# Graph network kernel: 60 instead of 55 of 202 edge groups sorted by source, fp32 products for their units, two VectorE operations on ScalarE

**Profiler page.** How to read it: one execution, slowest core, us unless ns; L and a number is a source line. 1 busy time by engine, 2 the same in 40 slices (tenths; PEclk the granted TensorE clock), 3 DMA queues, 4 the chain that set the end, 5 groups by cost and what they waited for, 6 DMA issues and landing times.

```text
span 3488.7 us, 52142 instructions
## 1 busy us (share of the span) xinstructions
PE 2350.9 (67%) x18382; PEld 1685.8 (48%) x18382; DVE 1557.9 (45%) x3122; ACT 992.8 (28%) x2195; POOL 1813.7 (52%) x1853
## 2 busy tenths in 40 slices
PE   3999999788888862465666656565656666565443
PEld 2555555444444432354555545454545555454443
DVE  6799998334443332233433333333333433342333
ACT  4677777000000012122222222222222222222222
POOL 5356664554555547455454554545455454546553
PEclk9999999888988875677777767777777777776565
DMA  6657777659555512322222222222222222221111
GB/s 228 190 195 241 220 215 213 166 173 194 177 177 177 177 43 65 81 43 48 47 49 48 48 44 46 44 47 49 48 43 49 46 49 47 44 47 46 37 38 36
DMA packets 478170, 346.43 MB, mean 99 GB/s; under 512 B 357844, under 2 KB 428687, under 8 KB 474253
## 3 DMA queue, kind: packets, MB, share of 16 engines
q1 hardware_dynamic: 367443, 272.49, 27.7%
q0 software_dynamic: 54240, 57.23, 7.5%
q10 hardware_dynamic: 56250, 13.52, 1.9%
HBM read 200.58 MB, written 142.39 MB: 98 GB/s over the span
## 4 chain that ended last, share of the span: by engine, by line
PE 38%; another core or an unknown queue 22%; issue 21%; DVE 10%; ACT 4%; DMA 3%; SPq 2%; DVEq 1%; POOL 0%; ACTq 0%; POOLq 0%
PE agg_ps L1513 5%; PE u_ps L1644 4%; PE cnt_ps L1605 4%; PE agg_ps L1654 4%; PE cnt_ps L1384 3%; DVE arena L1836 3%; PE u_ps L1640 2%; PE agg_ps L1613 2%; PE agg_ps L1390 2%; PE agg_ps L1391 2%; PE t_ps L1597 2%; PE v_ps L1630 1%; DMA overlapping_rows<-A_sb 1%; DVEq L2153 1%
## 5 line engine op out<-in xcount | busy, mean ns | idle before, releaser
L976 POOL DMA_INDIRECT A_sb<-source_terms,src_cur x1172 | 1123.2, 958 | 1015.8 <-ACT src_cur L1183 681.4
L927 POOL DMA_INDIRECT sorted_edges<-pm_row,pm_to x440 | 478.9, 1089 | 333.5 <-DVE pm_to L1942 210.3
L1644 PE MATMUL u_ps<-arena 128*128 128x64 bf16 x3399 | 234.2, 210 | 323.8 <-issue 323.2
L1836 DVE TENSOR_TENSOR arena<-iota_code,arena 128x2048 f16<-128x2048 f16 (+1 forms) x392 | 435.9, 1184 | 29.9 <-PE cnt_ps L1384 26.6
L1513 PE MATMUL agg_ps<-A_sb,arena 128*128 128x448 f16 x1911 | 414.6, 369 | 45.5 <-issue 42.4
L1071 ACT ACTIVATE A_sb<-cnt_ps 128x392 f32 (+1 forms) x784 | 386.8, 499 | 148.5 <-PE cnt_ps L1384 96.0
L1644 PEld LDWEIGHTS u_ps<-arena 128*128 128x128 bf16 x3399 | 191.2, 110 | 362.8 <-issue 354.4
L2155 DVE TENSOR_TENSOR A_sb<-A_sb,agg_ps 65x48 f32 (+1 forms) x290 | 77.8, 268 | 615.0 <-remote 468.6
L1218 ACT ACTIVATE A_sb<-u_ps 128x256 f32<-128x256 f32 x143 | 55.1, 385 | 898.0 <-remote 509.2
L1513 PEld LDWEIGHTS agg_ps<-A_sb,arena 128*128 128x128 bf16 x1911 | 189.7, 101 | 242.9 <-issue 99.3
L1605 PE MATMUL cnt_ps<-Wedge,A_sb 128*128 128x128 f32 x1172 | 240.4, 362 | 98.1 <-issue 91.0
(11 more groups left out here) (302 smaller groups left out, 3385.6 us busy)
## 6 DMA issues: line engine op xcount, KB each, us to landing
counts_matrix<-A_sb SPq DMA_DIRECT2D x14, 5488.0 KB
A_sb<-counts_matrix SPq DMA_DIRECT2D x12, 5488.0 KB
arena<-in_edge_attr_dram SPq DMA_DIRECT2D x96, 256.0 KB
sorted_edges<-zrow SPq DMA_DIRECT2D x11, 1716.0 KB
A_sb<-source_terms,src_cur POOLq DMA_INDIRECT x1172
arena<-sorted_edges SPq DMA_DIRECT2D x143, 128.0 KB
overlapping_rows<-A_sb SPq DMA_DIRECT2D x1, 13056.0 KB, 39.5
A_sb<-in_edge_attr_dram SPq DMA_DIRECT2D x50, 256.0 KB
```

The lines of the kernel that those rows point to most:

```text
L927: pool.indirect_dma_start(out=sorted_d, out_offset=bass.IndirectOffsetOnAxis(ap=pm_to[:, k, j:j + 1], axis=0), in_=pm_row[:, k, j, :], in_ ...
L976: pool.indirect_dma_start(out=gath[k][:, j * F:(j + 1) * F], out_offset=None, in_=p_d, in_offset=bass.IndirectOffsetOnAxis(ap=src_cur[k][: ...
L1644: ins = pe.matmul(u_ps[:, j * F:(j + 1) * F], lane_p[u % 2][:, a, j * P:(j + 1) * P], P3[:, 2 * b + a, part, :], start=False, stop=(part = ...
L1836: ins = dve.tensor_tensor(hot_rows[:, slots], iota_code[:, 0:n, :].unsqueeze(1).to_broadcast([P, AT_ONCE * SUB // 2, n, 2]), turned[:, bas ...
```

**Old kernel.**

- median of 3 runs: 3483.36 us (3467.33 to 3493.13)
- profiled execution: 3490.46 us, span 3488.7 us
- PE, PEld busy: 2350.9 us (67%), 1685.8 us (48%)
- DVE, ACT, POOL busy: 1557.9 (45%), 992.8 (28%), 1813.7 us (52%)
- granted TensorE clock: 0.786 of full speed on average

**Task.**

```python
def reference(x, src, dst, edge_attr, ...):          # N = 6250 nodes, E = 206250 edges sorted by dst, 64 features
    h = relu(mean_dst(x[src]) @ Wl1 + bl1 + x @ Wr1)                 # 6250 x 128
    h = relu(mean_dst(h[src]) @ Wl2 + bl2 + h @ Wr2)
    x = layernorm(x + h @ Wout + bout)
    m = selu(concat(x[src], edge_attr) @ W1a + b1a) @ W1b + b1b      # one row for each edge
    h = concat(x, mean_dst(m), u)
    return layernorm(x + selu(h @ W2a + b2a) @ W2b + b2b)
```

**Change tried.**

- A twelfth range of five groups is sorted: 60 groups in units and 142 in slots. Stage 1 sorts 15 groups, with two groups in blocks 4, 6, 8, 10 and 12; stage 2 sorts 45 as before. The slots with unit steps end at 116 instead of 121.
- The units' p[src]: the lane masks are fp32 and multiply the fp32 rows of p once, where bf16 masks multiplied three bf16 parts; the splitting of p at the start of the last stage is gone.
- The mean of layer 1 (sums times inverse count) and the spans' shift by one are made by ScalarE; VectorE's remaining operations of the layer are placed later in the block.

```diff
-NR = 11
+NR = 12
-IN_STAGE1 = 10
+TWO_SORTS = (4, 6, 8, 10, 12)
+IN_STAGE1 = 10 + len(TWO_SORTS)
-PLACE_AT = 16
-SLOT_AT = 32
+PLACE_AT = (16, 32)
+SLOT_AT = (32, 48)
-LAST_STEP = 121
+LAST_STEP = NEGC - 26
...
-        lane_p = [edge_buf1(2 * UT * P // 2).bitcast(BF16).rearrange("p (a n) -> p a n", a=2) for _ in range(2)]
+        lane_p = [edge_buf1(2 * UT * P).rearrange("p (a n) -> p a n", a=2) for _ in range(2)]
...
         def sorted_in(s):
-            return [s - FIRST_SORT] if FIRST_SORT <= s < FIRST_SORT + IN_STAGE1 else []
+            if not FIRST_SORT <= s < NSB - 1:
+                return []
+            first = s - FIRST_SORT + sum(t < s for t in TWO_SORTS)
+            return [first, first + 1] if s in TWO_SORTS else [first]
...
-            sp.wait_ge(p_split, P_SPLIT + 5)
...
+            def lanes_above(m):
+                act.wait_ge(win_in, m * (16 * SETS) + 16 * WROWS)
+                act.wait_ge(win_turned, m + 1)
+                act.activation(rel[:, 0].rearrange("p i (r c) -> p i r c", c=ROW), win[:, :, :, 0:ROW], ACT.Copy, bias=1.0).then_inc(rel_ready, 1)
+
+            def mean_terms(m):
+                act.wait_ge(layer_dve, m * 4 + 3)
+                act.wait_ge(uv_ready, m + 1)
+                for c in range(NCH):
+                    ins = act.activation(ht[:, c, :], u_ps[0:CH, c * H:(c + 1) * H], ACT.Copy, scale=inv_c[:, c:c + 1])
+                ins.then_inc(layer_dve, 1)
...
                 else:
-                    move_counts(s, half, 0, turned)
+                    move_counts(s, half, 0, 1)
+                    if s < NSB - 1:
+                        lanes_above(s + 1)
+                    mean_terms(s - 2)
+                    move_counts(s, half, 1, turned)
...
-            def split_p(part):
-                act.wait_ge(p_split, P_SPLIT + 2 * part) if part else act.wait_ge(p_back, P_BACK + 16)
-                act.activation(P3[:, :, part, :], p_rows, ACT.Copy).then_inc(p_split, 1)
...
-                    if k == PLACE_AT:
-                        for q in sorted_in(s):
+                    for q, at in zip(sorted_in(s), PLACE_AT):
+                        if k == at:
                             place_group(q)
...
                     for a in range(2 if 2 * b + 1 < SRC_BLOCKS else 1):
-                        for part in range(3):
-                            ins = pe.matmul(u_ps[:, j * F:(j + 1) * F], lane_p[u % 2][:, a, j * P:(j + 1) * P], P3[:, 2 * b + a, part, :],
-                                            start=False, stop=(part == 2), skip_group_check=True)
+                        ins = pe.matmul(u_ps[:, j * F:(j + 1) * F], lane_p[u % 2][:, a, j * P:(j + 1) * P], p_rows[:, 2 * b + a, :],
+                                        start=False, stop=True, skip_group_check=True)
...
                 if not known or s >= 2:
-                    layer(s - 2)
+                    inverse_counts(s - 2)
...
-                for q in sorted_in(s):
+                for q, at in zip(sorted_in(s), SLOT_AT):
                     sort_group(q)
-                    make_hot(s, half, begun, SLOT_AT)
-                    begun = SLOT_AT
+                    make_hot(s, half, begun, at)
+                    begun = at
+                    if at == SLOT_AT[0]:
+                        own_terms(s - 2)
                     slot_group(q)
...
+            def own_terms(m):
+                dve.wait_ge(layer_dve, m * 4 + 4)
+                if m > 0:
+                    dve.wait_ge(h_relu, m)
+                dve.tensor_tensor(hv[:, :, :], ht[:, :, :], grid(v_ps, H), ALU.add).then_inc(h_ready, 1)
...
-            def split_p(part):
-                dve.wait_ge(p_split, P_SPLIT + 2 * part + 1)
-                dve.tensor_tensor(p_rows, p_rows, P3[:, :, part, :], ALU.subtract).then_inc(p_split, 1)
```

More of the change, by code:

```diff
@@ L337, in build @@
         assert at[0] * 4 <= 4 * SRC_BLOCKS * SBN
-        P3 = edge_buf1(SRC_BLOCKS * 3 * F // 2).bitcast(BF16).rearrange("p (b a f) -> p b a f", a=3, f=F)
-        p_at = at1[0]
         p_rows = edge_buf1(SRC_BLOCKS * F).rearrange("p (b f) -> p b f", f=F)
-        at1[0] = p_at
         attr_p = [edge_buf1(UT * F) for _ in range(UNIT_RING)]
@@ L481, in build @@
         rows_back, ROWS_BACK = wide_out, 16
-        p_split, P_SPLIT = parts_in, 48
         unit_in, UNIT_IN = [rows_ready, win_turned, rel_ready], [NSB, NSB + 1, (SETS + 1) * NSB + 1]
@@ L535, in placed @@
         def placed(q):
-            return cnt_ps[q % 2][:, 0:NCELL] if IN_STAGE1 <= q < SOONER else t_ps[:, SBN:SBN + NCELL]
+            return cnt_ps[(q - IN_STAGE1) % 2][:, 0:NCELL] if IN_STAGE1 <= q < SOONER else t_ps[:, SBN:SBN + NCELL]
         def sorted_in(s):
-            return [s - FIRST_SORT] if FIRST_SORT <= s < FIRST_SORT + IN_STAGE1 else []
+            if not FIRST_SORT <= s < NSB - 1:
+                return []
+            first = s - FIRST_SORT + sum(t < s for t in TWO_SORTS)
+            return [first, first + 1] if s in TWO_SORTS else [first]
         def fin_stage(h, stage):
@@ L602, in superblock @@
                     store_h(s - 2, half)
-                    load_group(s - 2)
+                    for q in sorted_in(s + 1):
+                        load_group(q)
+                if s == NSB - 2:
+                    load_group(IN_STAGE1)
                 if s == NSB - 1:
-                    for q in range(s - 1, IN_STAGE1 + PRING):
+                    for q in range(IN_STAGE1 + 1, IN_STAGE1 + PRING):
                         load_group(q)
@@ L619, in _ @@
             superblock(1, 1)
-            for r in range(2):
+            for r in range(IN_STAGE1 // RG):
                 blank(r)
@@ L626, in _ @@
                         sp.wait_ge(pm_gone[0], 16 * EJ)
-                    if s - FIRST_SORT + 1 < NR:
-                        blank(s - FIRST_SORT + 1)
+                    if s - FIRST_SORT - 1 + IN_STAGE1 // RG < NR:
+                        blank(s - FIRST_SORT - 1 + IN_STAGE1 // RG)
             sp.wait_ge(xT_ready, NSB - 2)
@@ L936, in _ @@
                 if m == FIRST_SORT:
-                    pool.wait_ge(pm_blank, PM_BLANK + 32)
+                    pool.wait_ge(pm_blank, PM_BLANK + 16 * (IN_STAGE1 // RG))
                 for q in sorted_in(m):
@@ L1088, in superblock @@
                     move_counts(s, half, 2, turned)
-                else:
-                    move_counts(s, half, 0, turned)
+                elif s == 1:
+                    move_counts(s, half, 0, 1)
+                    lanes_above(s + 1)
+                    move_counts(s, half, 1, turned)
+                else:
+                    move_counts(s, half, 0, 1)
+                    if s < NSB - 1:
+                        lanes_above(s + 1)
+                    mean_terms(s - 2)
+                    move_counts(s, half, 1, turned)
                 if not known or s < NSB - 1:
@@ L1252, in _ @@
             for h in range(NEGC):
-                if h < 3:
-                    split_p(h)
                 selu_parts(h)
@@ L1696, in unit_step @@
                 if k == 2:
-                    pe.wait_ge(p_split, P_SPLIT + 5)
+                    pe.wait_ge(p_back, P_BACK + 16)
                 if 2 <= k < UNITS + 2:
@@ L1823, in rel_windows @@
                 dve.wait_ge(win_turned, m + 1)
-                dve.tensor_scalar(rel[:, 0].rearrange("p i (r c) -> p i r c", c=ROW), win[:, :, :, 0:ROW], 1.0, None, ALU.add).then_inc(rel_ready, 1)
+                if m == 1:
+                    dve.tensor_scalar(rel[:, 0].rearrange("p i (r c) -> p i r c", c=ROW), win[:, :, :, 0:ROW], 1.0, None, ALU.add).then_inc(rel_ready, 1)
                 for i in range(SETS):
@@ L1861, in superblock @@
                     find_windows(s + 2)
-                for q in sorted_in(s):
+                for q, at in zip(sorted_in(s), SLOT_AT):
                     sort_group(q)
-                    make_hot(s, half, begun, SLOT_AT)
-                    begun = SLOT_AT
+                    make_hot(s, half, begun, at)
+                    begun = at
+                    if at == SLOT_AT[0]:
+                        own_terms(s - 2)
                     slot_group(q)
+                if s >= 2 and not sorted_in(s):
+                    make_hot(s, half, begun, SLOT_AT[0])
+                    begun = SLOT_AT[0]
+                    own_terms(s - 2)
                 make_hot(s, half, begun, SB_GROUPS)
@@ L1876, in every, with inverse_counts @@
                 return ap.unsqueeze(1).to_broadcast([CH, NCH, f])
+            def inverse_counts(m):
+                dve.wait_ge(uv_ready, m + 1)
+                dve.tensor_scalar(ctmp[:, :], t_ps[0:CH, SBN:SBN + NCH], 1.0, None, ALU.max).then_inc(layer_dve, 1)
+                dve.wait_ge(layer_dve, m * 4 + 1)
+                dve.reciprocal(inv_c[:, :], ctmp[:, :]).then_inc(layer_dve, 1)
+                dve.tensor_tensor(cnt_all[:, m, :], t_ps[0:CH, SBN:SBN + NCH], zero_c[:, :], ALU.add).then_inc(layer_dve, 1)
+            def own_terms(m):
```

(3 more changed lines are left out.)

**Outcome.** Change in run time: +3.7%.

The kernel after the change took 3617.71 us (median; 3581.47 to 3637.64) against 3484.28 us (3467.33 to 3496.91) before: the ratio is 1.0368, 95% interval 1.0331 to 1.0404. It is 133 us slower. The forecast was 3423 us.

A forecast was written before the change was run, and what follows sets the result against it. TensorE was taken as fullest in stage 1, short-step order and TensorE's pauses as setting the edge stage; +43, -125, +20, +10 and -8 us were put together at -60 us, giving 3423 us, range 3320 to 3520.

The forecast's parts named there:

- the term of +20 us: Units' products in the edge stage: fp32 columns stream a little longer than the bf16 ones, +20 us.
- Shorter pauses: -125 us: TensorE before the units' products, edge stage: 24 records become 16, pauses shrink 0.8 us a unit over 156 units, -125 us.
- Stage 1: +10 us forecast: Stage 1: five more sorted groups near +22 us, against the mean now on ScalarE; +10 us in all.
- The moves to ScalarE: Stage 1: the mean, now on ScalarE, set at 0.7 us a block against the five more groups' +22 us.
- More units, fewer slots: +43 us: Edge stage: 13 more units and 5 fewer slots, +81 - 38 = +43 us.
- The split of p: -8 us: Start of the edge stage: the split of the source terms goes, -8 us.
- The way to the other side that was named: Units' products: instruction supply keeps pauses at 2.3 us a unit; 13 more, longer units make 3550 us; slower by over 1%: 0.17.

**Why the prediction was wrong.**

It forecast 3423 us, 60 us faster, from five terms, with a chance of 0.17 for slower by over 1%. The kernel became 133 us slower, which has two causes: the twelfth range of sorted groups costs 83 us, of which some 40 in stage 1, and the fp32 products cost 50 us. The range was priced at +53 us by the forecast, in two terms. The products were to give 105 us back, in two more, so 155 of the 193 us between forecast and measurement lie there.

**The fp32 products hold TensorE much longer: the term of +20 us, and the step that failed worst.** The forecast took 16 fp32 records to cost about 0.13 us a unit more than 24 bf16 ones, as columns that stream a little longer. At full clock, starts in the traces put a unit's products at 0.70 us before and 1.69 us after. Over 156 units that is +154 us of TensorE at full clock, and the granted clock there is 0.74. With the three bf16 parts put back into the changed kernel, TensorE was busy 1266 us in the edge stage; with the fp32 products it was busy 1442 us, 176 more. Priced alone, in a kernel whose gathers are replaced by plain loads and which has no pauses, the fp32 products made 143 units 141 us longer (2465.76 against 2324.68 us; 115 us by the ratios to the kernel before of each).

What was left out is the weights. The units' masks have 128 columns of weights; the fp32 products on which the forecast leaned, for their short pauses, have 65. In the trace of the last-named kernel, fp32 records start 112 ns apart with 128 weight columns, whether 64 or 128 columns move, and 59 ns apart with 65 weight and 48 moving columns. Where the moving columns do set the time (192 of them over 65 weight columns, 163 ns) one costs 0.85 ns, so 64 alone would take 54 ns a record, 0.87 us a unit and 27 us over 156 units (an estimate). That is near the forecast's +20: it had the columns about right and the weights not at all. The Trainium skill, TensorE: Matmul & The Clock Gate, section "Weight-path perf modes — Fast Weight Load (FWL) and DoubleRow", states that the fast weight load is on when there are 128 weights and the input type is not FP32. This case agrees: with a 128 x 128 mask and 64 columns, bf16 records start 29 ns apart and fp32 ones 112 ns (medians of the traces with plain loads). By that rule the change swapped the one fast case for a slow one.

**Shorter pauses: -125 us, right in kind and near in size.** TensorE's pauses put down to issue were expected to shrink by 0.8 us a unit. All idle time of TensorE in the edge stage was 116 us less with the fp32 products than with the bf16 parts put back, and 98 us less in the kernel before with only the products changed. How much of that is pauses is less sure. From 2000 to 3000 us the pauses sum to 254.8 us for 82 units before and 211.6 us for 85 units after, 3.1 and 2.5 us a unit; with the bf16 parts put back they are 300.8 us, but in the kernel before with only the products changed, in a profiled run well above its median, they are 267.4 us and so no shorter. The forecast had read them at the units' products alone, where 190.7 us fell to 68.4; the attribute products that follow went from 16.2 to 89.5. The pauses don't belong to one instruction; they go with the gathers. With the eight indirect gathers of a slot replaced by one plain load, none was left, the granted clock rose to 0.98, and the kernel took 2324.68 us.

**Stage 1: +10 us forecast, +41 measured, as one cost was left out.** The forecast charged 22 us for five more sorts and took off 10 for the mean on ScalarE. Both are about right. In one block of the kernel with only the moves to ScalarE, VectorE is busy 37.4 of 39.0 us, so a second sort finds no room there. In the changed kernel one sort with its slots costs VectorE 3.9 us, 1.3 for the sort (502.75 to 504.06 us) and 2.6 for the slots (515.30 to 517.86 us, timeline of VectorE):

```profile
502.75 0.17 DVE L1959 TENSOR_SCALAR pm_cell<-pm_ends 128x8 int32<-128x8 int32 x1
...
504.06 11.32 DVE L1852 TENSOR_TENSOR arena<-iota_code,arena 128x2048 f16<-128x2048 f16 x8
515.30 0.35 DVE L1970 TENSOR_TENSOR pm_slot<-pm_scan,t_ps 128x200 f32<-128x200 f16 x1
...
517.86 3.30 DVE L1852 TENSOR_TENSOR arena<-iota_code,arena 128x2048 f16<-128x2048 f16 x3
```

Five of them make 20 us. With the third clearing moved back behind block 2, stage 1 was 673.4 us: 28 longer than with the moves to ScalarE alone (645.1 us), but only 14 longer than the unchanged stage 1 on that run's own chip (659.8 us), and the moves give something back in it. So the sorts cost between 14 and 28 us; no kernel had them without the rest.

What the forecast missed is that the third range is cleared ahead of block 2, in the queue that then loads x. TensorE waited 12.87 us for x instead of 4.08, and its granted clock over 160 to 225 us was 0.82. With the third clearing later the wait was 2.06 us, the clock there 1.00, and stage 1 20 us shorter.

**The moves to ScalarE** were to give 0.7 us a block, 10 us in all. With them alone stage 1 was 645.1 us, 3 to 8 us shorter than in three traces without them (648.0 to 653.2 us), and the kernel no faster by its interval (0.9985, 0.9959 to 1.0010).

**More units, fewer slots: +43 us.** This was the right size at most. With the bf16 parts, the edge stage grew by 20 us from 55 sorted groups to 60 (2160.0 to 2179.5 us), or by 30 against the kernel before. With stage 1, the twelfth range loses even with the cheap products: 3567.77 against 3480.57 us.

**The split of p: -8 us.** Nothing came of it. From the first attribute product to the first unit's product it is 117.4 us before (1320.2 to 1437.6) and 118.6 us after (1363.0 to 1481.6).

The way to the other side that was named, pauses that stay at 2.3 us a unit with 3550 us, had the right sign and the wrong reason: TensorE's idle time did shrink, and the longer products more than took it back.

**What to carry to other kernels.**

Before swapping several bf16 matmuls for one fp32, measure start to start in a row of matmuls with the same number of weight columns, type and moving columns; fewer instructions isn't less time when each loads 128 columns of weights. When an engine shows pauses that nothing explains, look at what else runs then, not at the instruction behind them: here the pauses and the low clock both went when a slot's eight indirect gathers did, and with them half of the edge stage. Before adding work to a stage, read how full every engine is within one block, and which queue the new transfer goes into ahead of what.

**What the chip showed that was not expected.**

- Leaving GpSimd's indirect gathers out of the edge stage more than halved it, 2150.0 to 985.5 us, though GpSimd was busy only half of that time (252 of 500 us). TensorE's pauses went from 255 us in 1000 to none in 700. In the trace of before, 81% of the pause time falls within runs of gathers, which fill about two thirds of the time. Which part of a gather does it is open.
- With 128 weight columns and 64 moving ones, an fp32 record takes as long as with 128 moving ones (112 ns), and almost four times a bf16 record (29 ns); as fp32 makes two records of a matmul, one fp32 product took 224 ns where three bf16 parts took 87.
- A wait for x that was 9 to 11 us longer cost stage 1 about 20 us. The rest goes with the granted clock of 0.82 in the stretch around and behind it. As a mix of the levels 2.4 and 1.2 GHz that is 23 of 65 us at the lower one, worth up to 12 us (an estimate).
- The kernel with fp32 products and eleven ranges varied by 4% from run to run (3415.17 to 3566.51 us), the kernel before by 1%. Why is open.
